# Attention scores of two heads at once, each on half the rows of the array, in a group norm and attention block

### What is the reference?

```python
B, C, H, W = (16, 512, 32, 32)
NUM_HEADS = 8
...
xn = ((xg - mean) * jax.lax.rsqrt(var + EPS)).reshape(b, c, s)
xn = (xn * norm_g[None, :, None] + norm_b[None, :, None]).astype(x.dtype)
qkv = jnp.einsum('oc,bcs->bos', qkv_w, xn) + qkv_b[None, :, None]
hd = c // NUM_HEADS
q, k, v = jnp.split(qkv, 3, axis=1)
...
scale = 1.0 / math.sqrt(math.sqrt(hd))
w = jnp.einsum('bhct,bhcs->bhts', q * scale, k * scale)
w = jax.nn.softmax(w.astype(jnp.float32), axis=-1).astype(qkv.dtype)
a = jnp.einsum('bhts,bhcs->bhct', w, v).reshape(b, c, s)
h = jnp.einsum('oc,bcs->bos', proj_w, a) + proj_b[None, :, None]
return (xf + h).reshape(b, c, *spatial)
```

### What was edited?

The stacked copies and their DMAs go. Scores of both heads are made together, in odd steps, for the two steps that follow; each head's operands lie on their own 64 partitions, and each product of halves is a product of its own with 64 rows. VectorE makes its copies of the turned tile before the maxima, and the exponential of tile t+1, in place of t+2, stands in step t. q_nat and k_nat have two buffers.

```diff
-        q_nat = sb("q_nat", [P, 2, S], F16)
-        k_nat = sb("k_nat", [P, 2, S], F16)
-        q_st = sb("q_st", [P, 2, 2, S], F16)
-        k_st = sb("k_st", [P, 2, 2, 2, S], F16)
+        q_nat = sb("q_nat", [P, 2, 2, S], F16)
+        k_nat = sb("k_nat", [P, 2, 2, S], F16)
...
-            def score_tile(t):
-                buf, head, q0 = t // NT % 2, t % 2, t % NT // 2 * P
+            def score_pair(t):
+                buf, q0 = t // NT % 2, t % NT // 2 * P
                 for bank in range(2):
-                    for part in range(2):
-                        last = nc.tensor.matmul(scores[:, t % 2, bank * HALF:(bank + 1) * HALF],
-                                                q_st[:, buf, head, q0:q0 + P],
-                                                k_st[:, buf, head, part, bank * HALF:(bank + 1) * HALF],
-                                                start=part == 0, stop=part == 1)
-                last.then_inc(scores_ready, 1)
+                    for j, (i, k) in enumerate(((0, 0), (1, 0), (0, 1))):
+                        for head in range(2):
+                            rows = slice(head * HD, (head + 1) * HD)
+                            last = nc.tensor.matmul(scores[:, head, bank * HALF:(bank + 1) * HALF],
+                                                    q_nat[rows, buf, i, q0:q0 + P],
+                                                    k_nat[rows, buf, k, bank * HALF:(bank + 1) * HALF],
+                                                    start=j == 0, stop=j == 2)
+                            if bank == 1 and j == 2:
+                                last.then_inc(scores_ready, 1)
...
                     pe.wait_ge(probs_ready, TB * b + t + 1)
-                    if not (final and t + 2 >= TB):
-                        if (t + 2) % NT == 0:
-                            pair = (t + 2) // NT
-                            pe.wait_ge(q_stacked, 64 * CT * b + 64 * (pair + 1))
-                            pe.wait_ge(k_stacked, 64 * CT * b + 64 * (pair + 1))
-                        score_tile(t + 2)
+                    if t % 2 == 1 and not (final and t + 1 >= TB):
+                        if (t + 1) % NT == 0:
+                            pe.wait_ge(qkv_lo, 24 * b + 6 * ((t + 1) // NT) + 4)
+                        score_pair(t + 1)
...
                         turned_hi(b, t, bank)
-                    if not (final and t + 2 >= TB):
-                        exp_tile(b, t + 2)
+                    if not (final and t + 1 >= TB):
+                        exp_tile(b, t + 1)
...
-                    nat, stacked = (q_nat, q_stacked) if kind == "q" else (k_nat, k_stacked)
-                    if begun(count := 64 * CT * b + 64 * pair):
-                        dve.wait_ge(stacked, count)
-                    full, hi = qkv32[:, n % 2, :], nat[:, 0, part * HALF:(part + 1) * HALF]
+                    nat = q_nat if kind == "q" else k_nat
+                    if begun(count := TB * b + NT * (pair - 1)):
+                        dve.wait_ge(scores_ready, count)
+                    full, hi = qkv32[:, n % 2, :], nat[:, pair % 2, 0, part * HALF:(part + 1) * HALF]
...
-                    if not (final and t + 2 >= TB):
-                        max_tile(b, t + 2)
+                    more = t % 2 == 1 and not (final and t + 1 >= TB)
+                    for bank in range(2):
+                        turned_lo(b, t, bank)
                     if aggregate:
                         gn_aggregate(c)
-                    for bank in range(2):
-                        turned_lo(b, t, bank)
+                    if more:
+                        max_tile(b, t + 1)
+                        max_tile(b, t + 2)
...
-            def stack_q(b, pair):
-                buf, h = pair % 2, HD
-                sp.wait_ge(qkv_lo, 24 * b + 6 * pair + 3)
-                for dst, head, src, part in ((0, 0, 0, 0), (h, 0, 0, 1), (0, 1, h, 1), (h, 1, h, 0)):
-                    sp.dma_start(q_st[dst:dst + h, buf, head, :], q_nat[src:src + h, part, :]).then_inc(q_stacked, 16)
...
-            def stack_k(b, pair):
-                buf, h = pair % 2, HD
-                sp.wait_ge(qkv_lo, 24 * b + 6 * pair + 4)
-                for head in range(2):
-                    for dst in (0, h):
-                        sp.dma_start(k_st[dst:dst + h, buf, head, :, :], k_nat[head * h:(head + 1) * h, :, :])\
-                            .then_inc(k_stacked, 16)
```

More of the change, by code:

```diff
@@ L195, in attention_block @@
         qkv_lo = sem("qkv_lo")
-        q_stacked = sem("q_stacked")
-        k_stacked = sem("k_stacked")
         scores_ready = sem("scores_ready")
@@ L403, in _ @@
             wait_bank_left(-1, BEFORE[-2])
[L404 to L407, removed]
+            pe.wait_ge(qkv_lo, 4)
+            score_pair(0)
             in_loop(pe, batch)
@@ L530, in _ @@
             exp_tile(0, 0)
-            exp_tile(0, 1)
             in_loop(act, batch)
@@ L745, in qkv_split_lo @@
                     full = qkv32[:, n % 2, :]
-                    hi, lo = (nat[:, i, part * HALF:(part + 1) * HALF] for i in range(2))
+                    hi, lo = (nat[:, pair % 2, i, part * HALF:(part + 1) * HALF] for i in range(2))
                 nc.gpsimd.tensor_tensor(lo, full, hi, ALU.subtract).then_inc(qkv_lo, 1)
@@ L899, in batch @@
                         at, kind, pair, part = chunk
-                        if at + 2 == t and kind in "qk" and part == 1:
-                            (stack_q if kind == "q" else stack_k)(b, pair)
                         if at + 1 == t and kind == "p":
@@ L921, in _ @@
                 sp.dma_start(w_qkv_in[:, :, W_PARTS[n]], by_tile[:, :, W_PARTS[n]]).then_inc(w_loaded[n], 16)
-            stack_q(-1, 4)
-            stack_k(-1, 4)
             sp.dma_start(w_proj_in, proj_wT.rearrange("(c p) o -> p c o", p=P)).then_inc(w_proj_loaded, 16)
+            sp.wait_ge(gn_done, 3 * CT)
             in_loop(sp, batch)
```

### What did one profiled run look like?

One profiled execution on the slowest core, in us unless ns is written; L12 is line 12 of the kernel. 1 busy time (PEld: TensorE's weight loads), 2 busy tenths in 40 slices (PEclk: granted clock), 3 DMA queues, 4 the chain that ended last, 5 costly groups with the idle time before them and its releaser, 6 DMA issues.

```text
span 4000.2 us, 84567 instructions
## 1 busy us (share of the span) xinstructions
PE 3940.3 (99%) x29376; PEld 2408.7 (60%) x29376; DVE 2989.0 (75%) x4423; ACT 2676.7 (67%) x4873; POOL 930.8 (23%) x794
## 2 busy tenths in 40 slices
PE   7999999999999999999999999999999999999999
PEld 4666666566666665665656656566565665666655
DVE  7887877768777687776877768777687776877766
ACT  5676766767667676676766767666676666767665
POOL 2122212222122221222222222221222212223121
PEclk9999999999999999999999999999999999999999
DMA  4223122231222322222222222222222222231222
GB/s 121 53 56 93 51 83 74 61 88 53 81 76 61 92 51 78 80 63 83 63 75 72 68 77 65 75 70 70 75 65 84 61 79 69 62 91 54 56 65 64
DMA packets 193880, 285.69 MB, mean 71 GB/s; under 512 B 22400, under 2 KB 92032, under 8 KB 193408
## 3 DMA queue, kind: packets, MB, share of 16 engines
q1 hardware_dynamic: 193408, 279.54, 25.1%
HBM read 136.33 MB, written 34.08 MB: 43 GB/s over the span
## 4 chain that ended last, share of the span: by engine, by line
PE 97%; ACT 1%; issue 1%; DVE 1%; DMA 0%; POOL 0%; SPq 0%; POOLq 0%; ACTq 0%; DVEq 0%
PE dense L260 33%; PE scores L319 23%; PE turned L359 22%; PE att_acc L331 18%; PE dense L340 1%; PE scores L260 1%; ACT probs L469 0%; DVE neg_max L584 0%; ACT pT L480 0%; DVE pT L591 0%; POOL xn L752 0%; DVE stats L551 0%; DMA k_st<-k_nat 0%; PE dense L281 0%; DMA pT<-x 0%
## 5 line engine op out<-in xcount | busy, mean ns | idle before, releaser
L584 DVE TENSOR_REDUCE neg_max<-scores 128x1 f32<-128x1024 f32 x1024 | 1251.8, 1222 | 880.6 <-PE scores L319 873.3
L480 ACT ACTIVATE pT<-turned 128x512 f16<-128x512 f32 x2048 | 1112.1, 594 | 790.2 <-PE turned L359 788.1
L591 DVE TENSOR_TENSOR pT<-turned,pT 128x512 f16<-128x512 f32 x2048 | 1307.1, 680 | 2.9 <-ACT pT L480 2.9
L469 ACT ACTIVATE probs<-scores,neg_max 128x1024 f32<-128x1024 f32 x1024 | 1145.2, 1118 | 78.6 <-DVE neg_max L584 75.4
L319 PE MATMUL scores<-k_st,q_st 128*128 128x512 f16 x4096 | 1058.2, 381 | 31.4 <-issue 24.2
L359 PEld LDWEIGHTS turned<-ident,probs 128*128 128x128 f32 x8192 | 958.1, 141 | 206.3 <-DVE pT L591 9.7
L359 PE MATMUL turned<-ident,probs 128*128 128x128 f32 x8192 | 1065.7, 273 | 2.5 <-DVE pT L591 2.5
L331 PE MATMUL att_acc<-pT,v_sb 128*64 128x512 f16 x6144 | 774.2, 384 | 0.0
L260 PE MATMUL dense<-xn,w_qkv 128*128 128x512 f16 x3048 | 699.6, 379 | 0.0
L319 PEld LDWEIGHTS scores<-k_st,q_st 128*128 128x128 f16 x4096 | 358.7, 98 | 537.9 <-issue 219.8
L260 PEld LDWEIGHTS dense<-xn,w_qkv 128*128 128x128 f16 x3048 | 298.5, 98 | 303.5 <-issue 1.0
(11 more groups left out here) (63 smaller groups left out, 1425.7 us busy)
## 6 DMA issues: line engine op xcount, KB each, us to landing
k_st<-k_nat SPq DMA_DIRECT2D x256, 256.0 KB, 4.0
x_in<-x SPq DMA_DIRECT2D x240, 256.0 KB, 2.9
q_st<-q_nat SPq DMA_DIRECT2D x256, 128.0 KB, 2.3
recip_rows<-recip_dram SPq DMA_DIRECT2D x256, 128.0 KB, 3.0
resid<-x SPq DMA_DIRECT2D x128, 256.0 KB, 3.0
out<-out_sb SPq DMA_DIRECT2D x128, 256.0 KB, 2.0
att<-att_first SPq DMA_DIRECT2D x16, 512.0 KB, 3.7
pT<-qkv_wT SPq DMA_DIRECT2D x3, 768.0 KB, 8.9
```

The costliest lines, as they stand in the source:

```text
L469: nc.scalar.activation(probs[:, t % 2, :], scores[:, t % 2, :], ACT.Exp, bias=neg_max[:, t % 4:t % 4 + 1], accum_out=row_sum[:, t // 8 % 2 ...
L480: nc.scalar.activation(pT[:, t // 8 % 2, 0, 4 * bank:4 * bank + 4, t % 2, q0:q0 + P], turned[:, bank, :].rearrange("p (s q) -> p s q", q=P ...
L584: nc.vector.tensor_reduce(neg_max[:, t % 4:t % 4 + 1], scores[:, t % 2, :], AX.X, ALU.max, negate=True).then_inc(max_ready, 1)
L591: nc.vector.tensor_tensor(part[1], turned[:, bank, :].rearrange("p (s q) -> p s q", q=P), part[0], ALU.subtract).then_inc(pT_lo, 1)
```

### How long did it take before?

| | before |
|---|---|
| time, median of 3 (lowest, highest) | 3999.23 us (3998.1, 4000.97) |
| span of the profiled execution | 4000.2 us |
| busy: TensorE, VectorE, ScalarE, GpSimd | 99%, 75%, 67%, 23% |
| chain of waits: TensorE's share | 97% |
| granted TensorE clock, us 2100 to 2300 | 1.00 |
| first and last score product start | 46.1 and 3961.1 us |
| reading a row sum after the exponential, mean | 210 ns |

### Did it help?

Run time went up by 37.5%.

The changed kernel takes 5498.19 us (median of 4, 5491.16 to 5507.86) against 3998.66 us for the kernel before, measured beside it. The ratio is 1.3748, with a 95% interval of 1.3728 to 1.3767: 1,500 us slower. The forecast was 5,275 us with a range up to 5,450, so the direction and the greater part of the size were right and the time lies 48 us above the range.

What follows compares the result with a forecast made beforehand. TensorE bounded the kernel before; the change closes a loop of waits, making a pair 10.2 us against 7.65. 512 pairs make 5,222, less 32, plus 85 us outside the loop: 5,275 us, range 5,080 to 5,450.

Steps and rivals of the forecast that it cites:

- Main cause: Odd steps: TensorE, with 1.0 us of transposes and 1.3 of attention behind its scores, idles about 3 us.
- The loop that it added up: Odd step: scores, transposes, ScalarE's and VectorE's copies, maximum, signal, exponential and its sum wait on each other, 6.6 us.
- lost clock as a possible surcharge on the slow side: TensorE's idle time may cost granted clock; no size given.
- the 64-row products: Score products on TensorE: overlapping row halves take six slots, not eight, 1.72 to 1.30 us, 0.43 less a pair.
- the prediction's terms for the copies: Odd step: 0.70 us from ScalarE's copies starting until VectorE starts its own, then 1.28 us for these.
- the maximum with its signal: Odd step, after VectorE's copies: 1.23 us for the maximum and about 0.1 of signal.
- The pairs with no dense chunk: An eighth of pairs, with no dense chunk in the even step, take 0.5 us less, 32 us in all.
- Dense chunks in odd steps: The four dense chunks of a batch in odd steps fill TensorE's idle time and add nothing.
- The strongest way to a faster kernel: Copies or maximum wrongly put on the loop: wait hides, 220 us come back, about 3,780 us; chance of faster 0.04.
- Row halves that do not overlap: Score products on TensorE, slow side: no overlap adds 1.3 us a pair, 5,940 us; no separate chance given.

### Why was the prediction wrong in its size and right in its direction?

**Main cause: right.** The kernel is 1,500 us slower because TensorE waits in most odd steps, the ones that make the scores, and that costs clock too. The prediction said that the change ties scores, copies, maximum and exponential into a loop, since scores are now made one step before their probabilities are needed, and VectorE copies first. The changed kernel shows it: 6.51 us for the odd step against 6.6 forecast, with 2.60 us in which TensorE waits for the exponential (about 3 forecast), and 3.61 to 3.70 us for the even step at full clock against 3.6. With the first maximum moved ahead of the copies, and nothing else, the odd step fell to 4.40 us and the kernel from 5498.19 to 4352.36 us. With the same schedule but the 128-row products of before, the kernel took 5618.37 us: the loss of 1,500 us is the schedule's, not the products'. One sentence of the prediction misreads the kernel before: scores did not stand two steps ahead of their exponential, but in the same step with it, and both two steps ahead of the transposes that use the probabilities. The loop that it added up does not rest on that.

**The step that failed: the clock was given no time.** The sum priced each piece of TensorE's work at full clock and only named lost clock as a possible surcharge on the slow side. TensorE went from 99% busy to 76%, and behind its waits the granted clock fell again and again to the lower of its two levels, 1.2 GHz: always where waits came close together (2.40, 1.07 and 3.25 us, around an even step with no dense chunk), and at times behind a single wait of 2.60 us. The work after such a wait doubled in length or nearly so: transposes 1.97 us for 1.09, a dense chunk 4.87 us for 2.84. The odd steps were hardly touched, as the loop leaves TensorE slack there; the even steps, which are all TensorE, took 5.0 to 7.8 us for 3.61 in 114 cases. In the longest of them a stop of about 1 us in the transposes, which nothing in the profile explains, is included. With ten unused products put into the long waits (418 of them) the clock was 0.992 in place of 0.939 and the kernel took 5250.72 us: 247 us for the clock, and only 24 us between that time and the 5,275 forecast. The range failed by the same step: its upper end, 5,450, had room for 175 us.

The Trainium skill, in "TensorE: Matmul & The Clock Gate", section "What's actually happening", says that the slow clock is the default and that activity is what releases the full one. The traces agree: the granted clock is 0.54 in the even step behind the 3.25 us wait, and its mean is 0.999 in the kernel before, which hardly waits, 0.939 in the changed one, and 0.992 with the waits filled.

**A term that was mis-sized without harm: the 64-row products.** The prediction took six slots in place of eight, 0.43 us a pair. The two halves of the rows do overlap: twelve products take 1.47 us, as the twelve attention products in two halves of the columns take 1.49. But against the same schedule with 128-row products the saving is 0.17 us a pair. Twelve products hold TensorE for 1.40 us, not 1.30, before the transposes start; the copies start 0.05 us later behind the transposes; and a 64-row product behind a dense one costs 0.09 us. The first of these could be read in the kernel before: its twelve attention products hold TensorE for 1.42 us, from 2013.08 to 2014.50, and not for six slots. That the odd step came out at 6.51 us against 6.6 is in part luck: the prediction's terms for the copies (0.70 and 1.28 us) and for the maximum with its signal (1.33) measured 0.63, 1.21 and 1.25, which made up for the 0.15 us that it had too little. The pairs with no dense chunk took 0.68 us less than the others at full clock, where it had 0.5; over 64 pairs that is 12 us.

The Trainium skill, in "TensorE: Matmul & The Clock Gate", section "The mechanism", says that a weight load runs ahead of products in flight when it goes to other row groups or to the background buffer. The trace agrees with the first half: 64-row loads alternate between halves and stay hidden. It shows 128-row loads hidden behind 128-row products too, and at each change between the two sizes the load path idle for 0.42 us.

**Dense chunks in odd steps, right:** the four of each image with one kept their odd step at 6.51 us. **The strongest way to a faster kernel, wrong:** the copies and the maximum were on the loop. **Row halves that do not overlap (1.3 us more a pair), wrong:** twelve products in two row halves take 1.47 us.

### What carries over to other kernels?

When a change makes results for two steps at once in the buffers that one step used, ask how many steps ahead of their use they now are, and follow the order of instructions on each in-order engine from result to use: here the copies of one tile ahead of one reduction cost 1,146 us, lost clock included. When the sum says that TensorE will wait often, price the work after the waits at both clock levels, above all in stretches where its work is thin. Waits that recur can make added work pay.

### What did the runs show of the hardware that was not expected?

Waits of 2.4 to 3.25 us, none longer in the stretch shown, were enough to drop the granted clock where they followed one another. A single wait did it only at times: eleven of fifteen pairs in a row, with a full dense chunk in each, had one of 2.4 to 2.6 us and kept the clock at 1.00, and the next pair, with the same wait, lost it (0.70 in its even step). With the waits filled, 17 of the 30 that were left unfilled still lost it, and none of the 418 filled ones. What decides between the two is not shown. Ten products in each of those waits removed 247 us. Changing between 64-row and 128-row products has a price that a run of one kind does not show: 0.10 us ahead of the transposes and 0.09 us ahead of the scores, nearly half of what packing two heads into the array was to save. The kernel before pays about the same, 0.12 us, behind its attention products, which use half of the columns.
